# A routed expert layer: result planes of 1,792 token rows, a last stage of 14 columns, old rows added in the expert tiles

## The chip, the cores and the metric

The kernel runs on one core of a Trainium2 chip. The metric is the device time of one execution in microseconds (us). The kernel before takes 446.76 us (median of 3 runs, 446.66 to 447.35).

## What is computed

One decoder block with three sub-layers, each followed by a residual sum and a LayerNorm (eps 1e-5, no affine part). `x` is (32, 56, 128): 32 sequences of 56 tokens, 1,792 tokens of 128 numbers, all fp32. The context is (32, 1500, 128).

```python
x = layernorm(x + attention(x))            # 16 heads, random-feature (softmax-free) attention
x = layernorm(x + cross(x, ctx_1024))      # similarity to 1500 context rows, softmax, weighted sums, one projection
x = layernorm(x + ffn(x))                  # the part that matters here:

h = gelu(layernorm_k(x @ Wr1 + br1) * ln_scale + ln_bias)      # router, 64 hidden units
probs = softmax(h @ Wr2 + br2)                                 # 8 experts
top2 probabilities, divided by their sum  -> expert_mask       # two gates for each token, sum 1
for e in range(8):
    x1, x2 = split(x @ W1[e] + b1[e])                          # 128 -> 2 x 512
    output += ((x1 * gelu(x2)) @ W2[e] + b2[e]) * expert_mask[:, :, e]
```

The reference runs all eight experts over all tokens. The kernel runs each token only through its two.

## The kernel before

**Layout.** Two sequences form a pair, and there are 16 pairs (PAIRS). In SBUF a token of sequence b of pair t lies in partition b*64 + i, column t, for i below 56. So a column holds 112 tokens and 16 empty partitions, and the 1,792 tokens take 16 columns of 128 numbers.

**Stages.** Self attention (to about 96 us of the profiled execution), cross attention over the pairs (to about 268 us), the head of the last layer: second LayerNorm, which leaves its rows in `x2`, router, and routing tables (to about 317 us), the expert tiles (to about 423 us), and the last stage (to the end). Each engine has its own written-out program; semaphores are the only order between them. SyncE (SP) issues nearly all plain DMAs in program order, GpSimd (POOL) the indirect ones.

**Tables.** The two choices of every token, 3,584 in all, are sorted by expert and cut into KT = 35 tiles of 128 rows, each of one expert. `gidx` and `sidx` hold for every slot of a tile which row it reads and writes; `eki` holds the expert of each tile. They come out of one-hot matrix products (`which`, `what`, L1227) and a few short VectorE steps (L1687 to L1693), with `line1` (partition number plus 1) as one factor.

**Rows in DRAM.** `x2_rows` (x2d) has 2 * 2,048 rows of 128 + 8 numbers: each token of `x2` twice, once for each choice, with its eight gates behind. Row number p*32 + c*16 + t belongs to partition p, choice c, column t, so that empty partitions have rows too. SP stores `x2` by two DMAs of 128 partitions (L483) and the gates by two more (L486). `expert_rows` (yd) takes the results under the same numbering; its rows of empty partitions are zeroed by two DMAs early on.

**Expert tiles.** For tile k GpSimd gathers 128 rows into `xg[:, r]` (L630), a ring of RING = 4. TensorE turns them (L1236), ScalarE copies them to `xgT` (L871), TensorE multiplies by the first weights (L1246, 16 matmul records a tile), ScalarE makes the gelus (L883), VectorE the products (`gated`, L1707), TensorE multiplies by the second weights (`down`, L1256, 8 records). VectorE adds the bias (`yb`, L1717) and multiplies by the gate (`ys`, L1721); GpSimd scatters `ys` to `expert_rows` (L638), six tiles behind its gather. VectorE also copies half of the next tile's first weights (L1698) and its gates (L1725). The order of VectorE in the body of tile k is: weights of k+1, gates of k+1, result of k-2, products of k. TensorE's is: turn k+1, first product of k, `down` of k-1.

**Loops.** `tiles()` (L18) writes out the first tiles, puts the middle ones in a hardware loop whose body is `ring` tiles long, and writes out the rest. TensorE and VectorE call it with ring 4 and head 4 for the first 34 tiles: 4 tiles written out, 6 turns of a 4-tile body (tiles 4 to 27), 6 written out, and tile 34 by itself. ScalarE has a body of 2.

**Last stage.** When all scatters have landed, SP issues eight loads (L494), two (one for each choice) for each of four groups of four columns, into `wide`. GpSimd adds the first plane to `x2` (L653), VectorE the second (L1753), then VectorE makes the statistics (L1756, L1353), ScalarE a square root (L717), VectorE its reciprocal and a shift (L1375, L1763), and the normalised rows are written by ScalarE (L908) and partly by VectorE (L1767), in `last_stats` and `last_norm`. VectorE's order is stats 0, stats 1, norm 0, stats 2, norm 1, stats 3, norm 2, norm 3; ScalarE's is root 0, root 1, rows 0, root 2, rows 1, root 3, rows 2, rows 3. SP stores each group by two DMAs of 56 partitions with runs of 512 B (L501).

Of the kernel before, what the change touches and what calls it, by code (L numbers as in the profile page):

```python
# [13 lines left out]
P = 128  # L14
# [17 lines left out]
def before(t, n):  # L32

    return isinstance(t, int) and t < n
# [7 lines left out]
def build(nc, a, out):  # L42
# [23 lines left out]
    RING = 4  # L66
    yd = nc.dram_tensor("expert_rows", (2 * NT, D), F32, kind="Internal").ap()
    x2d = nc.dram_tensor("x2_rows", (2 * NT, D + E), F32, kind="Internal").ap()

    with ExitStack() as ctx:  # L70
# [20 lines left out]
        eps6 = sb("eps6", [P, 1])  # L91
        zero = sb("zero", [P, P])
# [127 lines left out]
        ys = sb("ys", [P, RING, P])  # L220
# [86 lines left out]
        d_zeroed = sem("d_zeroed")  # L307
# [57 lines left out]
        scattered = [sem(f"scattered{i}") for i in range(RING)]  # L365
        sums_loaded = [[sem(f"sums_loaded{i}_{q}") for q in range(PAIRS // QT)] for i in range(2)]
        o_first_sum = sem("o_first_sum")
# [5 lines left out]
        def rows_here(q):  # L373

            return 1 if q < PAIRS // QT - 2 else 2
# [44 lines left out]
        POOL_CONSTS = 17  # L420
# [5 lines left out]
        def _(sp):  # L426
# [41 lines left out]
            for b in range(2):  # L468
                pads = slice(b * HALF + T, (b + 1) * HALF)
                sp.dma_start(yd.rearrange("(p n) d -> p n d", p=P)[pads],  # L470
                             zero[pads].unsqueeze(1).broadcast_to([HALF - T, 2 * PAIRS, D])).then_inc(d_zeroed, 16)
# [13 lines left out]
            for c in range(2):  # L485
                sp.dma_start(rows2[:, c, :, D:], gates[:, 0]).then_inc(d_gates_stored, 16)  # L486

            sp.wait_ge(d_zeroed, 32)
            for r in range(RING):
                sp.wait_ge(scattered[r], 16 * ((KT - r + RING - 1) // RING))  # L490
            for q in range(PAIRS // QT):
                part = slice(q * QT, (q + 1) * QT)
                for i in range(2):
                    sp.dma_start(wide[:, i, part],  # L494
                                 yd.rearrange("(p c t) d -> p c t d", p=P, c=2)[:, i, part]).then_inc(sums_loaded[i][q], 16)
            for q in range(PAIRS // QT):
                part = slice(q * QT, (q + 1) * QT)
                sp.wait_ge(o_rows_act, q + 1)
                sp.wait_ge(o_rows_dve, q + 1)
                for b in range(2):  # L500
                    sp.dma_start(out.rearrange("(t b) i d -> b i t d", b=2)[b][:, part],  # L501
                                 wide[b * HALF:b * HALF + T, 0, part]).then_inc(o_stored, 16)
            sp.wait_ge(o_stored, 32 * (PAIRS // QT))

        @block.gpsimd
        def _(pool):
# [24 lines left out]
            pool.memset(eps5[:, :], 1e-5).then_inc(pool_consts, 1)  # L531
            pool.memset(one[:, :], 1.0).then_inc(pool_consts, 1)
# [7 lines left out]
            pool.iota(line1[:, :], [[0, 1]], base=1, channel_multiplier=1,  # L540
                      allow_small_or_imprecise_dtypes=True).then_inc(pool_consts, 1)
            pool.wait_ge(pool_consts, 16)
# [79 lines left out]
            top_row = pool.to_reg(2 * NT - 1)  # L622
            LAG = 6

            def gather(k):
                r = k % RING
                if k >= RING:
                    pool.wait_ge(f_rows_turned, k - RING + 1)
                    pool.wait_ge(f_gates_kept, k - RING + 1)
                pool.indirect_dma_start(xg[:, r], None, x2d, bass.IndirectOffsetOnAxis(ap=gidx[:, k:k + 1], axis=0),  # L630
                                        bounds_check=top_row, oob_is_err=False).then_inc(gathered[r], 16)

            def scatter(k):
                r = k % RING
# [7 lines left out]
            pool.wait_ge(d_rows_stored, 32)  # L642
            pool.wait_ge(d_gates_stored, 32)
# [5 lines left out]

            for q in range(PAIRS // QT):  # L650
                part = slice(q * QT, (q + 1) * QT)
                pool.wait_ge(sums_loaded[0][q], 16)
                pool.tensor_tensor(x2[:, part], x2[:, part], wide[:, 0, part], ALU.add).then_inc(o_first_sum, 1)  # L653

        @block.scalar
        def _(act):
# [58 lines left out]
            def deviations(n, first, end):  # L715
                act.wait_ge(ln_moments, n)
                act.activation(rstd[:, first:end], mv[:, first:end, 1], ACT.Sqrt, bias=eps5[:, :]).then_inc(ln_deviation, 1)  # L717
# [186 lines left out]
            def last_rows(q):  # L904

                act.wait_ge(ln_shift, q + 5)
                for t in range(q * QT + rows_here(q), (q + 1) * QT):
# [3 lines left out]
            deviations(5, 0, QT)  # L911
            for q in range(1, PAIRS // QT):
                deviations(q + 5, q * QT, (q + 1) * QT)
                last_rows(q - 1)
            last_rows(PAIRS // QT - 1)

        @block.tensor
        def _(pe):
# [312 lines left out]
            def turn_rows(k, r):  # L1231
                u = r % 2
                pe.wait_ge(gathered[r], 4 * (k - r) + 16)
# [37 lines left out]
            tiles(pe, KT - 1, RING, expert_tile)  # L1271
# [4 lines left out]
        def _(dve):  # L1276
# [363 lines left out]
            link(dve.tensor_scalar(pw[:, 3], pw[:, 1], 1.0, None, ALU.add))  # L1640
# [46 lines left out]
            link(dve.tensor_scalar(slot_token[:, :], table[:, 0], -1.0, float(2 * PAIRS), ALU.add, ALU.mult))  # L1687
            link(dve.tensor_tensor(slot_token[:, :], slot_token[:, :], table[:, 1], ALU.add))
# [23 lines left out]
            def result(k, r, e):  # L1712
                u = r % 2
                dve.wait_ge(f_result, k + 1)
                if not before(k, 2):
                    dve.wait_ge(f_scaled, k - 1)
                dve.tensor_tensor(yb[:, u], PS[:, 6 + u, 0:P], b2b[:, e, :], ALU.add).then_inc(f_biased, 1)  # L1717
                dve.wait_ge(f_biased, k + 1)
                if not before(k, RING):
                    dve.wait_ge(scattered[r], 4 * (k - r))  # L1720
                dve.tensor_scalar(ys[:, r], yb[:, u], gk[:, bass.ds(k * E + e, 1)], None, ALU.mult).then_inc(f_scaled, 1)  # L1721

            def keep_gates(k, r):
                dve.wait_ge(gathered[r], 4 * (k - r) + 16)
                dve.tensor_copy(gk[:, bass.ds(k * E, E)], xg[:, r, D:]).then_inc(f_gates_kept, 1)  # L1725
# [17 lines left out]
            tiles(dve, KT - 1, RING, expert_tile)  # L1743
# [5 lines left out]
            def last_stats(q):  # L1749
                part = slice(q * QT, (q + 1) * QT)  # L1750
# [7 lines left out]
                moments(q * QT, (q + 1) * QT).then_inc(ln_moments, 1)  # L1758

            def last_norm(q):  # L1760
                part = slice(q * QT, (q + 1) * QT)
                inverse_deviations(q + 5, q * QT, (q + 1) * QT)
# [3 lines left out]
                for t in range(q * QT, q * QT + rows_here(q)):  # L1766
                    last = dve.tensor_scalar(wide[:, 0, t], x2[:, t], mv[:, t, 0:1], rstd[:, t:t + 1], ALU.subtract,  # L1767
                                             ALU.mult)
                last.then_inc(o_rows_dve, 1)

            last_stats(0)
            for q in range(1, PAIRS // QT):
                last_stats(q)
                last_norm(q - 1)
            last_norm(PAIRS // QT - 1)


# [27 lines left out]
```

## Time and profile before

| what | value |
|---|---|
| median of 3 runs | 446.76 us |
| the profiled execution's own time | 446.7 us |
| its span, first to last instruction | 445.0 us |
| granted TensorE clock, mean | 0.93 |
| TensorE busy | 381.7 us |
| VectorE busy | 314.7 us |
| ScalarE busy | 225.8 us |
| GpSimd busy | 137.8 us |

The span is 1.7 us shorter than the execution's own time, and the execution is 0.06 us from the median. All times below are positions in this span. Busy time does not count waits, register work or the issuing of DMAs. A share of the clock of 1.0 is 2.4 GHz, 0.5 is 1.2 GHz.

### The profile page before, as it was taken

The page shows a single profiled execution, that of the slowest core. Times are in us where ns is not written, and L with a number is a line of the kernel's source. Part 1 is how long each engine was busy: PE and PEld are TensorE (multiplying, and loading weights), DVE is VectorE, ACT ScalarE, POOL GpSimd, SP SyncE. Part 2 cuts the span into 40 slices and gives each one's busy share as a digit, 9 for nine tenths or more (in the row PEclk, how much of TensorE's full clock was granted, in tenths as well). Part 3 has the DMA queues.
Part 4 walks back from the last instruction along what each step waited for, and adds up shares of the span by engine and source line. Part 5 has one row for each costly group of instructions (what it writes and reads, how often), then busy time and mean ns, then how long its engine had stood idle before and what let it go on. Part 6 is the DMA issues. An engine that isn't in the chain of part 4 may idle for free.

```text
span 445.0 us, 10341 instructions
## 1 busy us (share of the span) xinstructions
PE 381.7 (86%) x3237; PEld 301.5 (68%) x3238; DVE 314.7 (71%) x990; ACT 225.8 (51%) x585; POOL 137.8 (31%) x189
## 2 busy tenths in 40 slices
PE   8999999989999999999999898351499999999900
PEld 4566666557788877888876565240499999999800
DVE  3899999967856677666675347679367777777736
ACT  3555555525455554455553415443266666666504
POOL 4233211200010000110001030306737677777341
PEclk9999999999999999999999999555599999999965
DMA  5999920000555666556630330701111111112053
GB/s 126 212 247 226 375 85 1 0 2 1 140 141 160 182 159 187 148 141 152 186 80 1 91 100 0 186 5 12 29 29 42 46 46 46 49 39 52 16 187 85
DMA packets 33972, 44.64 MB, mean 100 GB/s; under 512 B 12650, under 2 KB 26733, under 8 KB 33932
## 3 DMA queue, kind: packets, MB, share of 16 engines
q1 hardware_dynamic: 31548, 39.78, 34.7%
q0 software_dynamic: 2240, 4.28, 4.0%
q8 instruction: 22, 0.36, 0.4%
q14 instruction: 18, 0.15, 0.1%
q10 hardware_dynamic: 144, 0.07, 0.1%
HBM read 38.74 MB, written 5.70 MB: 100 GB/s over the span
## 4 chain that ended last, share of the span: by engine, by line
PE 72%; DVE 16%; issue 4%; POOL 3%; ACT 3%; DMA 2%; DVEq 0%; ACTq 0%; SPq 0%; POOLq 0%
PE PS L1246 14%; PE PS L1063 10%; PE PS L1013 9%; PE PS L1041 9%; PE PS L1256 7%; PE PS L1025 5%; PE PS L988 3%; PE PS L1132 2%; PE PS L944 2%; DVE mx L1333 2%; POOL turned L619 2%; PE PS L979 1%; DVE phi L1344 1%; PE PS L955 1%; PE PS L937 1%
## 5 line engine op out<-in xcount | busy, mean ns | idle before, releaser
L1246 PE MATMUL PS<-xgT,arena 128*128 128x128 f32 x560 | 70.5, 281 | 0.0
L1246 PEld LDWEIGHTS PS<-xgT,arena 128*128 128x128 f32 x560 | 67.7, 198 | 0.0
L742 ACT ACTIVATE mid<-PS,nm 128x500 f32<-128x500 f32 x48 | 31.9, 673 | 51.8 <-DVE nm L1418 51.8
L1405 DVE COPY turned<-PS 128x500 f32<-128x500 f32 x48 | 32.5, 677 | 35.3 <-PE PS L1013 34.6
L1013 PE MATMUL PS<-ident,arena 125*128 125x125 f32 x384 | 51.5, 275 | 1.4 <-DVE turned L1405 0.7
L1041 PEld LDWEIGHTS PS<-arena,mid 125*64 125x64 f32 x768 | 43.0, 137 | 8.4 <-issue 8.3
L1013 PEld LDWEIGHTS PS<-ident,arena 125*128 125x128 f32 x384 | 41.3, 141 | 6.9 <-issue 3.2
L883 ACT ACTIVATE turned<-PS,b1c 128x128 f32<-128x128 f32 x140 | 39.9, 367 | 11.7 <-PE PS L1246 10.5
L573 POOL TENSOR_TENSOR rm_all<-rs,nm 128x1 f32<-128x1 f32 x16 | 3.7, 231 | 135.6 <-DVE nm L1418 135.6
L1041 PE MATMUL PS<-arena,mid 125*64 125x128 f32 x768 | 44.7, 273 | 0.0
L1707 DVE SCALAR_TENSOR_TENSOR turned<-PS,b1c,turned 128x128 f32<-128x128 f32 x140 | 39.4, 344 | 7.4 <-PE PS L1246 3.9
L1063 PE MATMUL PS<-turned,xw 128*64 128x500 f32 x192 | 43.8, 591 | 1.0 <-issue 1.0
L638 POOL DMA_INDIRECT expert_rows<-ys,sidx x35 | 35.4, 1011 | 25.4 <-DVE ys L1721 23.3
L630 POOL DMA_INDIRECT xg<-x_rows,gidx x35 | 36.1, 1032 | 14.6 <-issue 10.1
L1256 PE MATMUL PS<-arena,turned 128*128 x280 | 38.0, 279 | 1.2 <-DVE turned L1707 1.0
L1256 PEld LDWEIGHTS PS<-arena,turned 128*128 128x128 f32 x280 | 34.0, 192 | 2.5 <-issue 2.5
L548 POOL TENSOR_TENSOR phi<-phi,eps 128x512 f32<-128x512 f32 x16 | 16.6, 1039 | 61.1 <-ACT phi L666 61.1
L1411 DVE TENSOR_REDUCE m<-PS 128x1 f32<-128x500 f32 x48 | 32.5, 678 | 4.1 <-PE PS L1063 3.4
L728 ACT ACTIVATE turned<-PS 128x500 f32<-128x500 f32 x48 | 28.3, 589 | 9.6 <-PE PS L1013 9.5
L988 PE MATMUL PS<-wfeat,wide 128*128 128x512 f32 x64 | 30.5, 599 | 1.1 <-DVE phi L1344 1.1
L1025 PE MATMUL PS<-ident,mid 128*125 128x128 f32 x192 | 26.7, 275 | 0.7 <-DVE mid L1424 0.7
L1063 PEld LDWEIGHTS PS<-turned,xw 128*64 128x64 f32 x192 | 12.5, 136 | 21.1 <-issue 21.0
(227 smaller groups left out, 675.4 us busy)
## 6 DMA issues: line engine op xcount, KB each, us to landing
arena<-in_ctx SPq DMA_DIRECT2D x32, 672.0 KB
w1s<-in_L_ffn_W SPq DMA_DIRECT2D x8, 512.0 KB, 7.4
arena<-in_ctx SPq DMA_DIRECT2D x32, 78.0 KB
arena<-in_L_ffn_W SPq DMA_DIRECT2D x8, 256.0 KB, 4.8
x_rows<-xnT SPq DMA_DIRECT2D x2, 1024.0 KB, 7.0
wide<-expert_rows SPq DMA_DIRECT2D x8, 256.0 KB, 4.8
wide<-in_x SPq DMA_DIRECT2D x2, 448.0 KB
out<-wide SPq DMA_DIRECT2D x8, 112.0 KB
```

The source lines that it names most:

```text
L630: pool.indirect_dma_start(xg[:, r], None, x2d, bass.IndirectOffsetOnAxis(ap=gidx[:, k:k + 1], axis=0), bounds_check=top_row, oob_is_err=Fa ...
L638: pool.indirect_dma_start(yd, bass.IndirectOffsetOnAxis(ap=sidx[:, k:k + 1], axis=0), ys[:, r], None, bounds_check=top_row, oob_is_err=Fal ...
L883: last = act.activation(g2[:, u, c * P:(c + 1) * P], PS[:, 2 + 2 * u, c * P:(c + 1) * P], ACT.Gelu_apprx_tanh, bias=b1c[:, bass.ds(e * 2 * ...
L988: pe.matmul(psF[:, i * HM:(i + 1) * HM], xT[:, t], wfeat[:, i, :], start=True, stop=True).then_inc(done, 1)
L1013: last = pe.transpose(psC[:, g % 2, c * JP:(c + 1) * JP], cx[0:JP, k, g // 3, (g % 3) * CG + c], ident[0:JP, 0:JP])
L1025: last = pe.transpose(psE[0:JP, g % 2, c * P:(c + 1) * P], ex[:, j:j + JP], ident[:, :])
L1041: last = pe.matmul(psO[b * HALF:(b + 1) * HALF], etT[0:JP, g, c, b * HALF:(b + 1) * HALF], cx[0:JP, k, b, g * CG + c], start=(g == 0 and c ...
L1063: last = pe.matmul(psS[b * HALF:(b + 1) * HALF, g], xw[:, u, b * HALF:(b + 1) * HALF], cxT[:, u, b, g * W:(g + 1) * W], start=True, stop=True)
L1246: last = pe.matmul(PS[:, 1 + 2 * u + half, c * P:(c + 1) * P], w1t[:, u, half * F + c * P:half * F + (c + 1) * P], xgT[:, u], start=True, ...
L1256: last = pe.matmul(PS[:, 6 + u, 0:P], gg[:, u, f * P:(f + 1) * P], w2s[:, e, f, :], start=(f == 0), stop=(f == FT - 1))
L1405: dve.tensor_copy(cxT[:, u, g // 3, g % 3 * W:(g % 3 + 1) * W], psC[:, 1]).then_inc(b_ctx_odd, 1)
L1707: last = dve.scalar_tensor_tensor(out=gg[:, u, part], in0=PS[:, 1 + 2 * u, part], scalar=b1c[:, bass.ds(e * 2 * FT + c, 1)], in1=g2[:, u, ...
```

## The change

Result rows are numbered by token: row c*1792 + (the token's place in the output) instead of c, column and partition. What follows from it, and what goes with it:

- `x2_rows` and `expert_rows` have 3,584 rows. `x2` is stored by four DMAs of 56 partitions instead of two of 128, the gates likewise. The zeroing of `expert_rows` is gone. `line1`, `slot_token` and `top_row` follow the numbering, by one more memset and one more iota on GpSimd at the start.
- The gathered old row is added in the expert tile: `ys = yb * gate + xg[:, 0:128]`, one `scalar_tensor_tensor` in place of the `tensor_scalar`. As each token has two such rows, the sum of both planes holds the old row twice; so the gates are doubled, and the last norm takes four times the epsilon. `xg` must live until then: its ring grows to RING = 8, and the gather waits on `f_scaled` instead of `f_gates_kept`. `ys` keeps a ring of 4 (OUT_RING).
- TensorE's and VectorE's `tiles()` get ring 8 and head 8: 8 tiles written out, 2 turns of an 8-tile body, 10 written out, and tile 34.
- The last stage loads the planes as 14 full columns of 128 partitions, in six DMAs (columns 0 to 3, 4 to 8, 9 to 13, for each choice). One VectorE sum of the two planes replaces GpSimd's and VectorE's sums. The groups are 4, 4, 4 and 2 columns. ScalarE writes all rows but one column, which VectorE does. Each group is stored by one DMA of 128 partitions.

```diff
-    RING = 4
-    yd = nc.dram_tensor("expert_rows", (2 * NT, D), F32, kind="Internal").ap()
-    x2d = nc.dram_tensor("x2_rows", (2 * NT, D + E), F32, kind="Internal").ap()
+    RING = 8
+    OUT_RING = 4
+    TOKENS = B * T
+    PARTS = [(0, 4), (4, 9), (9, FULL)]
+    GROUPS = [(0, 4), (4, 8), (8, 12), (12, FULL)]
+    yd = nc.dram_tensor("expert_rows", (2 * TOKENS, D), F32, kind="Internal").ap()
+    x2d = nc.dram_tensor("x2_rows", (2 * TOKENS, D + E), F32, kind="Internal").ap()
...
-            return 1 if q < PAIRS // QT - 2 else 2
+            return 1 if q == len(GROUPS) - 1 else 0
...
-                sp.dma_start(yd.rearrange("(p n) d -> p n d", p=P)[pads],
-                             zero[pads].unsqueeze(1).broadcast_to([HALF - T, 2 * PAIRS, D])).then_inc(d_zeroed, 16)
...
-            rows2 = x2d.rearrange("(p c t) d -> p c t d", p=P, c=2)
-            for c in range(2):
-                sp.dma_start(rows2[:, c, :, 0:D], x2[:, :, :]).then_inc(d_rows_stored, 16)
+            rows2 = x2d.rearrange("(c t b i) d -> b c i t d", c=2, t=PAIRS, b=2)
+            for b in range(2):
+                for c in range(2):
+                    sp.dma_start(rows2[b, c, :, :, 0:D], x2[b * HALF:b * HALF + T, :, :]).then_inc(d_rows_stored, 16)
...
+            for n, (first, end) in enumerate(PARTS):
                 for i in range(2):
+                    sp.dma_start(wide[:, i, first:end],
+                                 yd.rearrange("(c p n) d -> p c n d", c=2, p=P)[:, i, first:end]).then_inc(sums_loaded[n], 16)
+            out_rows = out.rearrange("b i d -> (b i) d").rearrange("(p n) d -> p n d", p=P)
+            for q, (first, end) in enumerate(GROUPS):
                 sp.wait_ge(o_rows_act, q + 1)
+                if rows_here(q):
+                    sp.wait_ge(o_rows_dve, sum(1 for n in range(q + 1) if rows_here(n)))
+                sp.dma_start(out_rows[:, first:end], wide[:, 0, first:end]).then_inc(o_stored, 16)
...
                 if k >= RING:
                     pool.wait_ge(f_rows_turned, k - RING + 1)
-                    pool.wait_ge(f_gates_kept, k - RING + 1)
+                    pool.wait_ge(f_scaled, k - RING + 1)
...
-            for q in range(PAIRS // QT):
-                part = slice(q * QT, (q + 1) * QT)
-                pool.wait_ge(sums_loaded[0][q], 16)
-                pool.tensor_tensor(x2[:, part], x2[:, part], wide[:, 0, part], ALU.add).then_inc(o_first_sum, 1)
...
-            tiles(pe, KT - 1, RING, expert_tile)
+            tiles(pe, KT - 1, RING, expert_tile, head=RING)
...
-            link(dve.tensor_scalar(pw[:, 3], pw[:, 1], 1.0, None, ALU.add))
+            link(dve.tensor_scalar(pw[:, 3], pw[:, 1], 1.0, 0.5, ALU.add, ALU.mult))
...
-                dve.tensor_scalar(ys[:, r], yb[:, u], gk[:, bass.ds(k * E + e, 1)], None, ALU.mult).then_inc(f_scaled, 1)
+                dve.scalar_tensor_tensor(out=ys[:, o], in0=yb[:, u], scalar=gk[:, bass.ds(k * E + e, 1)],
+                                         in1=xg[:, r, 0:D], op0=ALU.mult, op1=ALU.add).then_inc(f_scaled, 1)
...
-            tiles(dve, KT - 1, RING, expert_tile)
+            tiles(dve, KT - 1, RING, expert_tile, head=RING)
...
-                dve.wait_ge(o_first_sum, q + 1)
-                dve.wait_ge(sums_loaded[1][q], 16)
-                dve.tensor_tensor(x2[:, part], x2[:, part], wide[:, 1, part], ALU.add).then_inc(o_sum, 1)
-                dve.wait_ge(o_sum, q + 1)
-                for t in range(q * QT, (q + 1) * QT):
+                first, end = GROUPS[q]
+                for n, (a, z) in enumerate(PARTS):
+                    if a < end and z > first:
+                        dve.wait_ge(sums_loaded[n], 32)
+                part = slice(first, end)
+                link(dve.tensor_tensor(x2[:, part], wide[:, 0, part], wide[:, 1, part], ALU.add))
+                for t in range(first, end):
                     last = dve.bn_stats(st[:, t], x2[:, t])
```

## Rows read from the trace of the kernel before

**Rows 1.** The span in 40 slices: tenths of TensorE busy, of its granted clock.
```profile
PE   8999999989999999999999898351499999999900
PEclk9999999999999999999999999555599999999965
```
**Rows 2.** The chain that ended last, 425 us on: start us, us, what.
```profile
425.99 2.89 DMA wide<-expert_rows
...
430.25 0.70 DVE xnT L1753
...
441.59 0.39 ACTq L70
```
**Rows 3.** The same chain, expert tiles: two `down` at turns, two first products written out.
```profile
336.72 1.15 PE PS L1256 x8
...
394.26 1.15 PE PS L1256 x8
...
403.94 1.79 PE PS L1246 x16
...
415.09 1.79 PE PS L1246 x16
```
**Rows 4.** Timelines of VectorE and TensorE: start us, us, engine, line, operation, tiles.
```profile
335.46 1.12 DVE L1707 SCALAR_TENSOR_TENSOR turned<-PS,b1c,turned 128x128 f32<-128x128 f32 x4
...
414.75 1.13 DVE L1707 SCALAR_TENSOR_TENSOR turned<-PS,b1c,turned 128x128 f32<-128x128 f32 x4 [0.15 <-ACT turned L883]
...
416.72 0.50 PE L1256 MATMUL PS<-arena,turned 128*128 x3
```
**Rows 5.** Groups of VectorE by shape: busy us, mean ns, idle before.
```profile
L1721 DVE TENSOR_SCALAR ys<-yb,gk 128x128 f32<-128x128 f32 x35 | 11.7, 335 | 7.3 <-DVE yb L1717 5.8
...
L1391 DVE SCALAR_TENSOR_TENSOR term_products<-xn,w_b 128x128 f32<-128x128 f32 x16 | 5.6, 348 | 1.9
```
**Rows 6.** SP's loads by line: first to second issue, then fourth; landing behind each pair.
```profile
L494 SPq DMA_DIRECT2D wide<-expert_rows x2: 333/382/432, 426.0 to 426.4; - x2
DMA to landing us min/median/max: 2.9/3.2/3.5
...
L494 SPq DMA_DIRECT2D wide<-expert_rows x2: 432/432/433, 426.8 to 427.3; - x2
DMA to landing us min/median/max: 4.0/4.4/4.8
```
**Rows 7.** Timeline of the last stage, all engines, columns as in the timeline above.
```profile
432.21 0.69 DVE L1753 TENSOR_TENSOR xnT<-xnT,wide 128x512 f32<-128x512 f32 x1
...
432.78 2.60 POOL L653 TENSOR_TENSOR xnT<-xnT,wide 128x512 f32<-128x512 f32 x2 [0.60 <-DMA wide<-expert_rows]
...
434.32 1.08 DVE L1763 SCALAR_TENSOR_TENSOR shift<-mv,rstd 128x4 f32<-128x4 f32 x1
...
437.67 0.16 DVE L1763 SCALAR_TENSOR_TENSOR shift<-mv,rstd 128x4 f32<-128x4 f32 x1
...
440.04 0.30 ACT L717 ACTIVATE rstd<-mv,eps 128x4 f32<-128x4 f32 x1 [0.92 <-DVE mv L1353]
...
440.30 1.67 ACT L908 ACTIVATE wide<-xnT,shift,rstd 128x128 f32<-128x128 f32 x4
```
**Rows 8.** One us of the last stores: busy of each engine, clock, DMA share, GB/s.
```profile
443.00:444.00 1.00, 0.00 (x0) 0.00 (x0) 0.00 (x0) 0.00 (x0) 0.00 (x0) 0.50 0.87 231
```
**Rows 9.** SP's last two stores by line: ns min/median/max of issuing, first and last issue.
```profile
L501 SPq DMA_DIRECT2D out<-wide x2: 387/412/438, 442.1 to 442.5; - x2
```
**Rows 10.** Timeline ahead of the expert tiles: the gates' stores, the first gather.
```profile
301.25 1.32 SPq L486 DMA_DIRECT2D x_rows<-gates  x2
...
314.94 1.26 POOL L630 DMA_INDIRECT xg<-x_rows,gidx  x1 [1.75 <-DVE gidx L1689]
```
**Rows 11.** The smaller instruction queue, whole span: packets, MB, share of 16 engines' time.
```profile
q14 instruction: 18, 0.15, 0.1%
```
**Rows 12.** The same queue, 340 to 394 us, five turns of the loops.
```profile
q14 instruction: 1, 0.01, 0.1%
```

More of the change, by code:

```diff
@@ L364, in build @@
         gathered = [sem(f"gathered{i}") for i in range(RING)]
-        scattered = [sem(f"scattered{i}") for i in range(RING)]
-        sums_loaded = [[sem(f"sums_loaded{i}_{q}") for q in range(PAIRS // QT)] for i in range(2)]
-        o_first_sum = sem("o_first_sum")
+        scattered = [sem(f"scattered{i}") for i in range(OUT_RING)]
+        sums_loaded = [sem(f"sums_loaded{n}") for n in range(len(PARTS))]
         chain = sem("chain")
@@ L484, in _ @@
             sp.wait_ge(r_gates, 1)
[L485 to L490, printed above, removed]
-            for q in range(PAIRS // QT):
-                part = slice(q * QT, (q + 1) * QT)
+            for b in range(2):
+                for c in range(2):
+                    sp.dma_start(rows2[b, c, :, :, D:], gates[b * HALF:b * HALF + T, 0]).then_inc(d_gates_stored, 16)
@@ L493, in _ @@
+            for r in range(OUT_RING):
+                sp.wait_ge(scattered[r], 16 * ((KT - r + OUT_RING - 1) // OUT_RING))
+            for n, (first, end) in enumerate(PARTS):
                 for i in range(2):
[L494 to L497, printed above, removed]
+                    sp.dma_start(wide[:, i, first:end],
+                                 yd.rearrange("(c p n) d -> p c n d", c=2, p=P)[:, i, first:end]).then_inc(sums_loaded[n], 16)
@@ L531, in _ @@
             pool.memset(eps5[:, :], 1e-5).then_inc(pool_consts, 1)
+            pool.memset(eps5x4[:, :], 4e-5).then_inc(pool_consts, 1)
             pool.memset(one[:, :], 1.0).then_inc(pool_consts, 1)
@@ L539, in _ @@
                       allow_small_or_imprecise_dtypes=True).then_inc(pool_consts, 1)
-            pool.iota(line1[:, :], [[0, 1]], base=1, channel_multiplier=1,
-                      allow_small_or_imprecise_dtypes=True).then_inc(pool_consts, 1)
-            pool.wait_ge(pool_consts, 16)
+            for b in range(2):
+                pool.wait_ge(pool_consts, 16 + b)
+                pool.iota(line1[b * HALF:(b + 1) * HALF, :], [[0, 1]], base=1 + b * T, channel_multiplier=1,
+                          allow_small_or_imprecise_dtypes=True).then_inc(pool_consts, 1)
+            pool.wait_ge(pool_consts, 18)
             pool.affine_select(out=below[:, :], in_=below[:, :], compare_op=ALU.is_ge, fill=0.0, base=-1,
@@ L713, in ready_table, with deviations @@
                 act.activation(spare[:, :], eps6[:, :], function)
-            def deviations(n, first, end):
+            def deviations(n, first, end, eps=eps5):
                 act.wait_ge(ln_moments, n)
-                act.activation(rstd[:, first:end], mv[:, first:end, 1], ACT.Sqrt, bias=eps5[:, :]).then_inc(ln_deviation, 1)
+                act.activation(rstd[:, first:end], mv[:, first:end, 1], ACT.Sqrt, bias=eps[:, :]).then_inc(ln_deviation, 1)
             def turned_x(p):
@@ L904, in last_rows @@
             def last_rows(q):
+                first, end = GROUPS[q]
                 act.wait_ge(ln_shift, q + 5)
-                for t in range(q * QT + rows_here(q), (q + 1) * QT):
+                for t in range(first + rows_here(q), end):
                     last = act.activation(wide[:, 0, t], x2[:, t], ACT.Identity, bias=shift[:, t:t + 1], scale=rstd[:, t:t + 1])
                 last.then_inc(o_rows_act, 1)
-            deviations(5, 0, QT)
-            for q in range(1, PAIRS // QT):
-                deviations(q + 5, q * QT, (q + 1) * QT)
+            deviations(5, *GROUPS[0], eps5x4)
+            for q in range(1, len(GROUPS)):
+                deviations(q + 5, *GROUPS[q], eps5x4)
                 last_rows(q - 1)
-            last_rows(PAIRS // QT - 1)
+            last_rows(len(GROUPS) - 1)
         @block.tensor
@@ L1718, in result @@
                 dve.wait_ge(f_biased, k + 1)
-                if not before(k, RING):
-                    dve.wait_ge(scattered[r], 4 * (k - r))
-                dve.tensor_scalar(ys[:, r], yb[:, u], gk[:, bass.ds(k * E + e, 1)], None, ALU.mult).then_inc(f_scaled, 1)
+                o = r % OUT_RING
+                if not before(k, OUT_RING):
+                    dve.wait_ge(scattered[o], 4 * (k - o))
+                dve.scalar_tensor_tensor(out=ys[:, o], in0=yb[:, u], scalar=gk[:, bass.ds(k * E + e, 1)],
+                                         in1=xg[:, r, 0:D], op0=ALU.mult, op1=ALU.add).then_inc(f_scaled, 1)
             def keep_gates(k, r):
-                dve.wait_ge(gathered[r], 4 * (k - r) + 16)
+                dve.wait_ge(gathered[r], 2 * (k - r) + 16)
                 dve.tensor_copy(gk[:, bass.ds(k * E, E)], xg[:, r, D:]).then_inc(f_gates_kept, 1)
@@ L1749, in last_stats @@
             def last_stats(q):
-                part = slice(q * QT, (q + 1) * QT)
-                dve.wait_ge(o_first_sum, q + 1)
-                dve.wait_ge(sums_loaded[1][q], 16)
-                dve.tensor_tensor(x2[:, part], x2[:, part], wide[:, 1, part], ALU.add).then_inc(o_sum, 1)
-                dve.wait_ge(o_sum, q + 1)
-                for t in range(q * QT, (q + 1) * QT):
+                first, end = GROUPS[q]
+                for n, (a, z) in enumerate(PARTS):
[4 more added lines that the diff above has]
+                for t in range(first, end):
                     last = dve.bn_stats(st[:, t], x2[:, t])
                 link(last)
-                moments(q * QT, (q + 1) * QT).then_inc(ln_moments, 1)
+                moments(first, end).then_inc(ln_moments, 1)
             def last_norm(q):
-                part = slice(q * QT, (q + 1) * QT)
-                inverse_deviations(q + 5, q * QT, (q + 1) * QT)
+                first, end = GROUPS[q]
+                part = slice(first, end)
+                inverse_deviations(q + 5, first, end)
                 dve.scalar_tensor_tensor(out=shift[:, part], in0=mv[:, part, 0], scalar=-1.0, in1=rstd[:, part],
                                          op0=ALU.mult, op1=ALU.mult).then_inc(ln_shift, 1)
[L1766 to L1769, printed above, removed]
+                for t in range(first, first + rows_here(q)):
+                    dve.tensor_scalar(wide[:, 0, t], x2[:, t], mv[:, t, 0:1], rstd[:, t:t + 1], ALU.subtract,
+                                      ALU.mult).then_inc(o_rows_dve, 1)
             last_stats(0)
-            for q in range(1, PAIRS // QT):
+            for q in range(1, len(GROUPS)):
                 last_stats(q)
                 last_norm(q - 1)
-            last_norm(PAIRS // QT - 1)
+            last_norm(len(GROUPS) - 1)
 def kernel(**inputs):
```

30 lines of the change are left out of this document (11 added, 19 removed).

## The prediction

> **What bounds the kernel now.** I read the slices first, to see which engine is full where. TensorE is at nine tenths or more nearly everywhere up to 423 us, with one hole of about 40 us in the routing (slices 26 to 29) and nothing in the last two slices [rows 1]. Then the chain that ended last, for the two places that the change touches: in the expert tiles it is TensorE's two products and little else [rows 3]; behind them it is one thing after the other, the loads, VectorE's passes, ScalarE's rows, the stores [rows 2, 7]. The timelines then say, inside these two stretches, who was late by how much [rows 4, 7]. The granted clock is at full in the tiles and half in the routing and at the end [rows 1]; in the tiles TensorE has no hole that the change could close or open, so I take the clock as it is. All sums are against the profiled execution, 446.7 us with a span of 445.0, which is 0.06 us from the median.
>
> **Expert tiles: the loops.** Six of the 35 `down` products stand in the chain with 1.15 us, the first at 336.72 and the last at 394.26, one in each turn of the loop; so a turn of four tiles takes 57.54 / 5 = 11.51 us. Written out, four tiles take 415.09 - 403.94 = 11.15 us [rows 3]. A turn therefore costs 0.36 us that the same tiles written out don't. The timelines say why: in the first body of a turn VectorE's products end at 336.58, 0.14 us before the `down` that needs them; written out they end at 415.88, 0.84 us before theirs at 416.72 [rows 4]. VectorE, not TensorE, pays for the turn, and its margin of 0.84 us isn't enough. The change leaves two turns of six: 4 x 0.36 = -1.4 us. Bounds: 0, if an 8-tile body has its late place twice, and -2.2, if the two turns left are hidden as well.
>
> **Expert tiles: the rest.** `ys` becomes a `scalar_tensor_tensor` with two tensors in SBUF. The nearest row of that form and size has a mean of 348 ns against 335 of the `tensor_scalar` [rows 5]. Some 0.01 us a tile lies in VectorE's margin of 0.84; if that cover were gone it would be 35 x 0.013 = 0.5 us. The last tile's is on the path, at 0.01. The gather's new wait (`f_scaled` of k-8) has always been met: GpSimd's scatter just ahead of it, of tile k-7, waited for a later one. Behind it only GpSimd's own next gathers and scatters queue. The ring of `ys` stays 4, so VectorE's wait for old scatters is the same. I take 0.
>
> **Before the tiles.** SP issues four stores of `x2` and four of gates instead of two and two. The two gate stores take 1.32 us to issue from 301.25, so four at most 2.7, done at 304; the first gather goes at 314.94, when the index comes from VectorE [rows 10]. 11 us of cover; without it the cost would be the 1.3 us of two more issues. The zeroing's removal frees two small transfers that nobody waits for. GpSimd's extra memset and iota come at the start, ahead of its first wait, in time that is idle. Halving rides on an operation that exists. All 0.
>
> One rule of the Trainium skill speaks against the stores: DMA: Bandwidth & Descriptors, section "Why a DMA increments its semaphore by 16 and not by 1", says that a plain DMA is cut over the largest number of engines up to 16 that divides its outer dimension, so 56 partitions go over 14. The trace agrees: the old output stores, 56 partitions each, keep 0.87 of the engines busy [rows 8], which is 14/16. By it the stores of `x2` get slower by an eighth under their cover, and the output stores, now of 128 partitions, get 16; the sum is the same.
>
> **Last stage, the loads.** The first load goes at 425.99, behind the last scatter [rows 2]; this distance stays. The first two loads (256 KB each) land at 428.9 and 426.4 + 3.5 = 429.9; the fourth, 1,024 KB in all, at 427.3 + 4.8 = 432.1 [rows 6]; the fifth, 1,280 KB, at 432.8, when GpSimd's idle wait for it ends [rows 7]. New loads: 256, 256, 320, 320, 320, 320 KB. By the same bytes per time the first part is there at 429.9, the second (1,152 KB) at 432.4, the third (1,792 KB) at about 434.1.
>
> **Last stage, the engines.** VectorE takes 432.21 - 430.25 = 1.96 us for a group of four (sum, statistics, averages) [rows 2, 7], and with one two-plane sum it is the same operation. GpSimd's sums go, 1.25 us of the chain at its start, and with them a stall: the shift at 434.32 takes 1.08 us, to the moment when GpSimd's pair of sums ends (435.38), while the same shift later takes 0.16 [rows 7]. So a norm without rows costs VectorE some 0.35. Then: stats 0 from 429.9 to 431.9. Stats 1 waits for part two: 432.45 to 434.4; here a transfer is late in GpSimd's place. Norm 0 to 434.75, stats 2 to 436.7, norm 1 to 437.05, stats 3 (two columns, 1.1) to 438.15. ScalarE takes 1.67 / 4 = 0.42 us a row and 0.30 for a root [rows 7]. Rows 0 run from 434.75 to 436.45; root 2; rows 1 from 437.05 to 438.75; root 3 to 439.05; rows 2 to 440.75; the last single row to 441.17. ScalarE, with four rows of a group in place of two or three, is what is late now. Before, it ended at 441.59 + 0.39 = 441.98 [rows 2]: -0.8 us.
>
> **Last stage, the stores.** Before, the last of two stores was issued at 442.5 and the span ended 2.5 us later [rows 9]. Now one store follows the last rows, at 441.3, with 128 KB: -0.4 us more, the issue that is left out. End at 443.8: the last stage gives -1.2 us. Bounds: if the loads run from the first byte as fast as between the fourth and the fifth (256 KB in 0.7 us), part one is there at 429.6 and part two at 431.2, before VectorE wants it, stats 1 ends 0.9 earlier and the stage gives -2.1; if they are a fifth slower than before, 0.
>
> **The sum.** -1.4 - 1.2 = -2.6 us: 446.7 - 2.6 = 444.1 us.
>
> **Rivals.**
> *The loads speed up.* Their rows lie in DRAM 7 KB from partition to partition instead of 16 KB, in longer runs (2 and 2.5 KB). At the rate of the bound just given the stage gives 0.9 us more: 443.2. Against it: the old transfer had the same pattern early and late and yet was slow early, so that the pattern isn't obviously its limit.
> *The longer loop doesn't stay in the instruction buffer.* Instructions come by transfers of 0.15 MB / 18 = 8 KB on the queue of the smaller streams [rows 11], and over five turns there is one [rows 12]: the 4-tile bodies stay. A body of 8 is twice as long. If VectorE's jump back has to fetch, there is one such jump (two turns). Its price: a load here takes 2.9 us to land when nothing is before it [rows 6]; less VectorE's margin of 0.84 that is 2.1 us, once: 446.2, no difference.
> The Trainium skill, Runtime: NRT & Kernel Launch, section "Instruction fetch mechanics", has such a rule: a taken branch to a page outside the current two-page window must wait for the fetch. No run here shows it yet, and over five turns the trace shows no such wait; it would give the 446.2 above.
> *VectorE is late in every tile of the long body* (the slower side). In a loop the wait values and addresses are worked out in registers. In the 4-tile body only the first tile pays. If from the fifth tile on the values have to be worked out anew, every tile of the 16 in the loop pays what the first pays now, 0.36: 5.8 us against today's 6 x 0.36 = 2.2, and the sum is +3.6 - 1.2 = +2.4: 449.1. It decides against the change once more than about 9 of the 16 tiles pay (9 x 0.36 = 2.2 + 1.2). For it: VectorE's margin in the later bodies of a turn is also smaller than written out. Against it: three of four tiles of today's body pay nothing.
> *The change does not do what it says.* If turns cost the same however they are arranged, and only the last stage acts: 445.5, still faster.
>
> **How the numbers follow.** Forecast (444.1, with its bounds, the case of the last stage alone included) 0.62; loads speed up (443.2) 0.15; instruction fetch (446.2) 0.14; late in every tile (449.1) 0.05; something of the last stage's new order that costs as much as it gives 0.04. A difference under 0.2% (0.9 us) can hardly be told from none in this kernel. Faster: 0.62 + 0.15 and a share of the fetch case, 0.80. Same: 0.13. Slower: 0.07. The range from 442.6 to 446.2 takes in the bounds of both terms but for their far ends together, and the fetch case, and leaves out the late tiles.
>
> **What would show it.** In the chain of the changed kernel only two `down` of 1.15 us, 11.15 us for four tiles elsewhere, and the last scatter some 1.4 us earlier. VectorE's sum starting about 3.9 us after the first load is issued, its second one waiting for a load; no GpSimd operation beside it and no shift of 1 us; ScalarE's rows back to back at the end; end of the span 17.8 us after the first load instead of 19.0. Wrong: a gap on VectorE some 2 to 3 us long in the middle of the tiles with an instruction packet in it; `down` of 1.15 us in most loop tiles; the last rows ending as late behind the loads as before.

## The result and the profile after

The changed kernel takes 442.17 us (median of 5 runs, 441.26 to 443.03), the kernel before 446.76 (445.86 to 447.42): a ratio of 0.9894, 95% interval 0.9873 to 0.9916, or 4.6 us less. I had forecast 2.6 us less, 444.1, and a range from 442.6 to 446.2. The direction was right, the size and the range were not. The two profiled executions stand further apart than the medians, 445.0 and 439.8 us of span.

The chain that ended last, in the expert tiles of the changed kernel (start us, us, what). These rows answer [rows 3]:

```profile
366.63 1.79 PE PS L1242 x16
368.42 0.99 PE PS L1252 x8
...
389.06 1.79 PE PS L1242 x16
...
400.22 1.79 PE PS L1242 x16
```

Four tiles take 400.22 - 389.06 = 11.16 us, as before where they were written out. In the whole chain of tiles only two groups of `down` products stand above 0.89 us, those of the first two bodies of the second long turn, with 0.99 and 0.91. None has 1.15.

The timeline of its last stage, all engines (start us, us, engine, line, operation, tiles, idle before and its releaser). These rows answer [rows 2, 6, 7]:

```profile
422.34 2.73 SPq L493 DMA_DIRECT2D wide<-expert_rows  x6
425.72 0.69 DVE L1753 TENSOR_TENSOR xnT<-wide 128x512 f32<-128x512 f32 x1 [5.89 <-DMA wide<-expert_rows]
...
429.10 0.69 DVE L1753 TENSOR_TENSOR xnT<-wide 128x512 f32<-128x512 f32 x1 [1.36 <-DMA wide<-expert_rows]
...
431.21 0.16 DVE L1763 SCALAR_TENSOR_TENSOR shift<-mv,rstd 128x4 f32<-128x4 f32 x1
431.29 0.69 DVE L1753 TENSOR_TENSOR xnT<-wide 128x512 f32<-128x512 f32 x1
...
433.59 1.65 ACT L904 ACTIVATE wide<-xnT,shift,rstd 128x128 f32<-128x128 f32 x4
...
435.33 2.02 ACT L904 ACTIVATE wide<-xnT,shift,rstd 128x128 f32<-128x128 f32 x5
```

The order is the forecast one. VectorE's sums begin 3.4, 6.8, 8.95 and 11.1 us behind the first load's issue (forecast: 3.9, 6.5, 8.8, 11.1). The second one waits 1.36 us for its load. Its third and fourth wait for nothing, no shift takes 1 us, and ScalarE writes its last nine rows with one break of 0.09 us. From the first load's issue to the end of the span it is 17.5 us (forecast: 17.8).

So in this profile both parts look nearly as forecast, and yet the span is 5.2 us shorter. I took both profiles apart at the same instructions.

| stretch, us | before | after | difference |
|---|---|---|---|
| start to the first feature product (L988, after L984) | 7.72 | 6.48 | -1.24 |
| from there to the first gather | 307.22 | 307.38 | +0.16 |
| first gather to the turn of the fourth tile's rows | 11.34 | 10.66 | -0.68 |
| that turn to the turn of the last tile's rows | 88.54 | 86.58 | -1.96 |
| last turn to the first load's issue | 11.17 | 11.24 | +0.07 |
| first load's issue to the end of the span | 19.0 | 17.5 | -1.55 |

Two differences, -1.24 and -0.68, lie where the change has no part that matters, and where the granted clock of TensorE rises from half to full. Windows from 320 to 325 us, before and then after (length, five engines' busy time with instructions, granted clock, DMA share, GB/s):

```profile
320.00:325.00 5.00, 5.00 (x28) 5.00 (x28) 1.61 (x6) 2.51 (x8) 2.12 (x3) 0.57 0.24 47
```
```profile
320.00:325.00 5.00, 5.00 (x40) 5.00 (x39) 2.17 (x9) 3.25 (x11) 2.35 (x3) 0.83 0.24 42
```

With 0.5 before the rise and 1.0 behind it, a mean of 0.57 over these 5 us is a rise at 324.3 us and one of 0.83 a rise at 321.7; TensorE runs 28 products in the one and 40 in the other. In the same way the clock of the start rises at 6.8 us before and at 4.3 after.

### The profile page after: what moved, and what is told of

It is laid out like the page before. It is cut to its first block, busy times and chain, and to the rows that moved or that the text cites. A ratio compares the mean times of both kernels' runs of the same rounds, so it can differ in the third digit from the quotient of the medians.

```text
span 439.8 us, 10249 instructions
## 1 busy us (share of the span) xinstructions
PE 378.2 (86%) x3237; PEld 299.6 (68%) x3238; DVE 312.0 (71%) x981; ACT 227.0 (52%) x588; POOL 135.4 (31%) x187
## 4 chain that ended last, share of the span: by engine, by line
PE 70%; DVE 15%; DMA 4%; issue 4%; ACT 3%; POOL 3%; SPq 1%; DVEq 0%; ACTq 0%; POOLq 0%
PE PS L1242 14%; PE PS L1059 9%; PE PS L1009 9%; PE PS L1037 8%; PE PS L1252 7%; PE PS L1021 4%; PE PS L984 4%; PE PS L1128 2%; PE PS L940 2%; DVE mx L1329 2%; POOL turned L620 2%; DMA arena<-in_ctx 2%; PE PS L975 1%; DVE phi L1340 1%; DMA wide<-expert_rows 1%
## 5 line engine op out<-in xcount | busy, mean ns | idle before, releaser
L631 POOL DMA_INDIRECT xg<-x_rows,gidx x35 | 37.9, 1083 | 12.1 <-issue 10.4
L984 PE MATMUL PS<-wfeat,wide 128*128 128x512 f32 x64 | 30.5, 599 | 1.1 <-DVE phi L1340 1.1
```

Source lines behind the costliest of these rows:

```text
L984: pe.matmul(psF[:, i * HM:(i + 1) * HM], xT[:, t], wfeat[:, i, :], start=True, stop=True).then_inc(done, 1)
```

## Experiments

### The same two kernels again

> The kernel before, unchanged. In the two profiles the changed kernel is 1.2 us ahead at the first feature product (6.5 us against 7.7) and gains another 0.7 us in the second expert tile, both where the granted TensorE clock rises from half to full (4.25 against 6.83 us, 321.68 against 324.27 us). Theory A, these 1.9 us are the moment at which the clock rises, which differs from execution to execution: this run's profile shows the first feature product and the second tile moved together with the rise, and the median is that of the kernel before, ratio 1.000 within 0.002. Theory B, they belong to the change: the rise stands at 6.8 us and 324.3 us again, and the first feature product at 7.7.

> The changed kernel, unchanged, beside the others on one chip. Theory A (clock rises at chance moments): median 4 to 4.6 us under the kernel before; the profile has its first feature product and its second tile where its own rise allows, somewhere between the two profiles seen so far. By steps that the profiles share, the change itself gives 2.0 us (turns) and 1.5 us (last stage), so 3.5 us, ratio 0.992; theory B (all of the 5.2 us between the profiles is the change): 5.2 us, ratio 0.988.

The kernel before against itself: ratio 1.0008 (0.9990 to 1.0026), median 447.0 of 12 runs. The changed kernel: 442.14 (6 runs), ratio 0.9898 (0.9869 to 0.9927), 4.4 us less than the 446.58 of the kernel before on that chip. Their windows of 320 to 325 us, the kernel before first:

```profile
320.00:325.00 5.00, 5.00 (x25) 5.00 (x25) 1.42 (x5) 2.73 (x8) 2.47 (x3) 0.50 0.25 51
```
```profile
320.00:325.00 5.00, 5.00 (x29) 5.00 (x29) 1.61 (x6) 2.55 (x9) 2.99 (x3) 0.60 0.28 57
```

This time the rise comes after 325 us in the one and at 324.0 in the other. The stretches behind it follow, whatever the kernel: first feature product at 8.09 and 7.40 us, from the first gather to the fourth tile 11.56 and 11.41. All fourteen profiles of this study lie in that order, save neighbours less than 0.1 us apart, from 6.40 us with a rise at 4.2 to 8.09 with a rise at 7.6. The rise does not follow TensorE's work. Its first ten products (of zeros) start at 1.13 and end at 3.6 us in all fourteen, and the next one starts at 3.4 to 3.75: earliest, at 3.43, in the second profile of the changed kernel, which has its rise only at 6.5. These next products stand 0.85 us apart at the half clock and 0.43 at the full one. The two rises move together, the second 317.4 us behind the first in each of the fourteen. Theory A holds: up to about 1.7 us at the start and 0.9 at the tiles belong to the moment of the rise, not to the kernel. 1.9 of the 5.2 us between my two profiles were chance.

### The loops alone

```diff
-            tiles(pe, KT - 1, RING, expert_tile)
+            tiles(pe, KT - 1, 2 * RING, lambda k, r: expert_tile(k, r % RING), head=2 * RING)
...
-            tiles(dve, KT - 1, RING, expert_tile)
+            tiles(dve, KT - 1, 2 * RING, lambda k, r: expert_tile(k, r % RING), head=2 * RING)
```

> The kernel before with only the two tile loops changed: 8 tiles written out, 2 turns of an 8-tile body, 10 written out; all rings, waits and the last stage as before. Theory 'turns' (each turn of the short body costs 0.33 to 0.36 us, and long turns cost at most the same): between -1.4 us (long turns cost as much) and -2.0 us (they cost nothing, as the profile of the changed kernel shows), ratio 0.9955 to 0.997. Rival 'ring' (it is the longer ring of gathered rows, not the loop, that freed VectorE): 0, ratio 1.000.

444.64 us (12 runs) against 446.58: ratio 0.9951 (0.9931 to 0.9970), -1.9 us. From the fourth to the last turn of rows it takes 86.63 us, against 88.54 and 88.47 of the kernel before. So it is the loop, not the ring of gathered rows. The ring theory falls. The timelines of TensorE say by how much the first tile of a turn is late, first in the kernel before (first short turn), then here (second long turn):

```profile
333.76 1.06 PE L1256 MATMUL PS<-arena,turned 128*128 x8
...
336.72 1.15 PE L1256 MATMUL PS<-arena,turned 128*128 x8
```
```profile
366.49 1.06 PE L1256 MATMUL PS<-arena,turned 128*128 x8
...
369.29 1.15 PE L1256 MATMUL PS<-arena,turned 128*128 x8
```

A written-out tile follows the one before by 2.79 us (11.15 / 4). By that the short turn's `down` at 336.72 is 0.17 us late, and the long turn's at 369.29 about on time. In both VectorE's products end 0.14 us before it. Here it is this line:

```profile
368.02 1.13 DVE L1707 SCALAR_TENSOR_TENSOR turned<-PS,b1c,turned 128x128 f32<-128x128 f32 x4
```

So VectorE comes last in both, but in the long body just in time. The `down` of the next tile stands 0.1 us late here, where in the short body it was 0.3. Nor is it the jump back that costs in the short body: the first of the six turns, into which no jump leads, pays 0.33 us like the others.

### All tiles written out, before and after

Both have `head=KT - 1` in the two calls of `tiles()`.

> The changed kernel with all 34 tiles written out on TensorE and VectorE, no loop there. If the two long turns cost nothing (the profile of the changed kernel has 2.79 us a tile throughout and one down product 0.1 us late): 0 against the changed kernel, ratio as that of after_again. If they still cost 0.33 us each or a fetch: 0.7 us or more faster. If written-out code were slower to fetch: slower, with packets of instructions and gaps beside them.

> The kernel before with all 34 tiles written out on TensorE and VectorE. Theory 'turns': from the fourth turn of gathered rows to the last one 86.5 us instead of 88.5, as in the kernel with written-out tiles behind the change. Its last stage is the fourth profile of the old one: 19.0 to 20.0 us from the first load's issue to the end, if what the profile before showed (19.0) was its short end; 19.0 again if not.

After the change: 442.62 us, ratio 0.9914 (0.9889 to 0.9940) beside 442.14 and 0.9898 of the looped one, no difference that can be told; its tiles take 86.46 us against 86.57. Before the change, in one execution: 86.46 against 88.5. So the six short turns cost 2.0 us in all, the two long ones 0.1. And its last stage is the fourth of the old form. The four of them take 19.0, 20.0, 19.4 and 20.0 us, the four of the changed kernel's form 17.5, 17.2, 16.9 and 17.0 (the last from the run with the short ring, below). Behind the start of VectorE's second sum they hardly vary: 12.6 to 12.8 us in the four old ones, 10.7 in each of the four new. What varies lies ahead of it, where loads are waited for. The runs below are read by this length too.

### The loads

> The changed kernel with only the first plane of the results loaded, three loads instead of six, and the sum made of that plane twice; so the second choice of each token is missing from the result. Times behind the first load's issue. Theory 'the loads set the pace of the first half': VectorE's sums, at 3.4, 6.2 to 6.8, 8.3 to 9.0 and 10.5 to 11.1 us in the changed kernel, stand at 2.8, 4.8, 7.1 and 9.3, back to back, and the end comes at 15.6 instead of 16.8 to 17.4. Rival 'VectorE and ScalarE set it': the first sum 0.6 sooner, the rest with it, end at 16.5.

The second sum waits for nothing. Its timeline:

```profile
423.92 1.29 SPq L493 DMA_DIRECT2D wide<-expert_rows  x3
426.73 0.69 DVE L1753 TENSOR_TENSOR xnT<-wide 128x512 f32<-128x512 f32 x1 [5.31 <-DMA wide<-expert_rows]
...
428.66 0.66 DVE L1753 TENSOR_TENSOR xnT<-wide 128x512 f32<-128x512 f32 x1
```

The sums stand at 2.8, 4.7, 6.9 and 9.1 us, the end at 15.4, again 10.7 behind the second sum: the loads set the pace of the first half in the changed kernel, by 1.4 to 2 us. In the kernel before they do so too, and unevenly. There GpSimd's second sum began 4.9, 6.0, 5.5 and 6.1 us behind the first load. In the profile my prediction stood on it was the earliest of the four. The second profile of the kernel before, GpSimd and then VectorE:

```profile
432.50 1.26 POOL L653 TENSOR_TENSOR xnT<-xnT,wide 128x512 f32<-128x512 f32 x1 [1.63 <-DMA wide<-expert_rows]
434.35 2.57 POOL L653 TENSOR_TENSOR xnT<-xnT,wide 128x512 f32<-128x512 f32 x2 [0.59 <-DMA wide<-expert_rows]
```
```profile
435.90 1.04 DVE L1763 SCALAR_TENSOR_TENSOR shift<-mv,rstd 128x4 f32<-128x4 f32 x1
```

Here GpSimd waits 1.63 us for a load, and VectorE 0.88 us for GpSimd. In [rows 7] VectorE's second sum came without a wait.

> The changed kernel with its six loads cut as columns 0 to 3, 4 to 7 and 8 to 13 instead of 0 to 3, 4 to 8 and 9 to 13. Theory 'the loads are late': in three profiles of the changed kernel VectorE's second sum waits for the second pair of loads and starts 6.2 to 6.8 us behind the first load's issue, 0.8 to 1.4 us after VectorE was free. With 1,024 KB instead of 1,152 KB ahead of it, it starts about 0.4 us sooner, and the end comes 0.3 to 0.5 us sooner, if the third pair is there in time. Rival 'ScalarE is late' (its rows set the end whatever VectorE does): 0.

442.11 us, ratio 0.9882 (0.9850 to 0.9914), not to be told from the changed kernel. The second sum did start earlier, at 5.7 us. But the third pair, now of 384 KB each, landed late: the third sum began at 8.7 us, where it stood before, and the end came at 17.2. In this profile the wait moved by one group. That need not be the cut: in `better` below, with the same loads, the third sum began at 8.0 us without a wait.

### GpSimd's part

```diff
+            for q, (first, end) in enumerate(GROUPS):
...
+                pool.tensor_tensor(x2[:, part], wide[:, 0, part], wide[:, 1, part], ALU.add).then_inc(o_sum, 1)
...
-                link(dve.tensor_tensor(x2[:, part], wide[:, 0, part], wide[:, 1, part], ALU.add))
+                dve.wait_ge(o_sum, q + 1)
```

> The changed kernel with the sums of the two planes made by GpSimd (one for each group) and not by VectorE. Theory 'GpSimd's sum costs at the start and holds VectorE up': GpSimd's 1.26 us for VectorE's 0.69 at the first group is +0.6 us, and where a GpSimd sum lies beside VectorE's short operation on two SBUF operands that operation takes 1 us instead of 0.16, as in the kernel before; together 0.6 to 1.5 us slower than the changed kernel. Rival 'the loads hide it' (the second pair lands so late that all before it is free): 0.6 or less, and VectorE, with 0.7 less a group to do, may be faster: -0.5 to +0.3.

442.92 us, ratio 0.9898 (0.9868 to 0.9928); last stage 17.4 us. The rival held: behind the start of the second sum it is 10.9 us against 10.7, so GpSimd's sums cost some 0.2 us, and the loads hide the first of them. This time only one shift was held up, to 0.29 us. In all five profiles with GpSimd's sums (0.29 here, 0.94 to 1.08 in the old form) the held-up shift ends 0.02 us behind the sum that GpSimd has under way, as above (435.90 + 1.04 against 434.35 + 2.57); how much of that sum is left when the shift begins is its length.

### The last rows and stores

> The changed kernel with VectorE writing 1, 1, 2 and 1 rows of the four groups (before the change it wrote 1, 1, 2, 2; the changed kernel has 0, 0, 0, 1). If handing VectorE's rows to ScalarE was part of the gain: the end comes 0.3 us or more later behind the first load than in the changed kernel. If, as my timeline had it, ScalarE is what is late at the end: 0.3 to 0.6 us sooner.

In its one execution the end comes at 16.7 us, 0.2 to 0.8 sooner than in the four new profiles, and ScalarE's last row starts at 13.8 us against 13.9 to 14.5. Behind the start of the second sum, with the loads left out, it is 10.1 us against 10.7. ScalarE's rows are what is late at the end; handing it all of them was not a source of the gain.

> The changed kernel with each group stored by two DMAs of 64 partitions instead of one of 128, as the kernel before had two of 56. My step priced the second issue at 0.4 us at the end: from the last row's start to the end of the span 3.3 us instead of 2.9. Rival 'the landing decides': 2.9 again.

From the last row's start to the end of the span it takes 4.4 us against 2.9, not the 3.3 of my step. SP's stores by line:

```profile
L502 SPq DMA_DIRECT2D out<-wide x8: 466/574/599, 434.0 to 439.7; - x8
```

The issue of 64 partitions takes SP 574 ns, that of 128 partitions in the changed kernel 351, that of 56 in the kernel before about 410 [rows 9]. With two for each group they queue up at the end.

### The ring

```diff
-    RING = 8
+    RING = 4
```

> The changed kernel with RING = 4: the gather of tile k then waits for the scaled result of k-4 instead of k-8, and the loops are the short ones again, six turns. My step said that the new wait on the scaled result costs nothing, because with the ring of 8 it is always met. Theory 'it is the ring that hides it': ys of k-4 stands some 2 us into tile k-2, the gather takes 0.3 + 2.6 to 3.6 us more, and the turn of k is due at the start of tile k-1: each tile then takes 5 to 6 us instead of 2.79, 70 to 100 us in all. Rival 'the ring isn't needed, it came for the loop': only the turns come back, +2.0 us.

512.99 us (one run), 71 us more. Its waits between 340 and 480 us (engine, line, releaser: us in total, times, longest):

```profile
POOL xg L631 <- DVE ys L1718: 77.3, 29, 4.5
```

The gather waits for `ys` 29 times, and TensorE for the gather 22 times, 40.1 us in total. My "0" for the new wait was right only because the ring went from 4 to 8 with it. Adding the old row in the tile costs a longer ring, and the longer ring brought the longer loop body.

### A version that beats both

As `parts4`, and VectorE writes two rows of the third group and both of the fourth (`return (0, 0, 2, 2)[q]`), ScalarE none of the fourth.

> As parts4, and VectorE writes the first two rows of the third group and both of the fourth; ScalarE has two rows less and none of the fourth. Theory 'loads, then ScalarE': in the profiles VectorE is done at 13.3 us behind the first load, ScalarE at 14.9; sharing the rows ends both at about 14, 0.9 us sooner, with the loads' 0.4 some 1.3 us under the changed kernel. Rival 'the stores set the end': each group's store takes 1.9 to 2.0 us to land whoever wrote it, and 256 KB of the third group stand before the last: less than 0.5 us.

440.88 us (6 runs), ratio 0.9855 (0.9826 to 0.9884) to the kernel before; last stage 15.7 us. Beside parts4, which ran next to it, that is 1.2 us less. The intervals of the two ratios overlap, but both stand over the same runs of the kernel before; of the six times of each, five here lie below all six of parts4 and the sixth below five. The changed kernel itself did not run beside them. The stage's 15.7 against 16.9 to 17.5 holds some luck: its third sum did not wait for loads. From the third sum on it takes 7.7 us, parts4 8.5, and that 0.8 is what the rows give. Its timeline:

```profile
434.24 0.86 ACT L907 ACTIVATE wide<-xnT,shift,rstd 128x128 f32<-128x128 f32 x2
...
434.64 0.60 DVE L1769 TENSOR_SCALAR wide<-xnT,mv,rstd 128x128 f32<-128x128 f32 x2
```

Both engines are done at 435.2 us, 13 us behind the first load instead of 15.

## Why the prediction was wrong in size

**The loops: right mechanism, wrong size.** -1.4 forecast, -2.0 measured. The price of a short turn was nearly right (0.33 by the whole stretch, 0.36 forecast). What failed is "the change leaves two turns of six" at full price: the two that are left cost 0.1 us together. I had that as the far bound, -2.2. VectorE comes last at the long turn too, but just in time, where in the short one it was 0.17 us late. Why it is sooner there is open, as no run varied VectorE's order alone.

**Instruction fetch.** The rival fell. The jump back of the long body shows no gap, and its tiles written out gain 0.1 us. The rule of the Trainium skill named with it (Runtime: NRT & Kernel Launch, section "Instruction fetch mechanics") is neither confirmed nor refuted: that the long body's instructions were at hand is all that the runs show.

**Late in every tile.** It fell: only the second turn's first two `down` products stand out.

**The rest of the tiles and the stage ahead.** Forecast 0, measured +0.07 at the last tiles, the longer `ys`, and nothing in front. I had read it wrongly in [rows 5]: the mean of 335 ns mixes 27 operations of 0.29 us and eight of 0.50. The last tile's took 0.29 before and takes 0.35 now, five times my 0.01. In the other tiles it stays under VectorE's margin. The four stores of gates and rows are hidden.

**The loads speeding up.** The first part landed some 0.5 us sooner than forecast, but of the next bytes nothing: 1,152 KB were read by 5.0 to 5.4 us behind the first issue in all four new profiles and by 5.4 to 5.7 in the four old ones. The new order of rows alone does little.

**The last stage: the base was off, and the new stage was summed too long.** -1.2 forecast, -1.55 between the two profiles, -2.4 between the means of four and four (19.6 and 17.15), beyond even my far bound of -2.1. Two terms failed, by some 0.6 us each.

The first is the base. "All sums are against the profiled execution": I took its 19.0 us as the stage before, and it was the shortest of four. Its time was 0.06 us from the median and gave no warning; its last stage was 0.6 us under the mean, its first feature product 0.3 us behind the mean of the fourteen profiles.

The second is the new stage, which I worked out to 17.8 us from operations. Its first half was right, the second sum at 6.5 us against 6.4 in the mean. Behind it I had 11.3 us, and all four new profiles have 10.7. In the profile after, 0.2 of that is two of VectorE's groups (2.19 us each, 2.3 forecast), 0.25 ScalarE's rows and the root between the last two groups of them, which costs 0.09 us there and not 0.30, and 0.2 the stretch from the last row's end to the end of the span (2.4, forecast 2.6). In the microsecond of its last store the DMA engines move 324 GB/s at a share of 0.92; before it was 231 at 0.87 [rows 8].

Where the 2.4 us come from, by the means of the four and four profiles: the second sum starts 0.5 us sooner; from the second to the fourth sum it was 5.7 us and is 4.4, and this is where the norms' rows and the held-up shift were on VectorE; behind the fourth sum it was 7.0 and is 6.3, nearly all of it from the last row's start to the end (3.5, now 2.9). The share of 1.25 us at the start that I gave to GpSimd's first sum was in fact mostly under the loads.

**Sum of the runs.** -2.0 (loops) - 2.4 (last stage) + 0.07 = -4.3 us, against 4.4 and 4.6 between the medians. Nothing of size is left to explain.

**The range** left out the far ends of both terms together (442.4), and both came in near or beyond their far ends. It had no term for what one profile cannot say: the place of the clock's rise and of the loads in the stage before.

## What to carry to other kernels

When a forecast rests on one profile, take the stage that the change replaces from operations as well as from the clock time, and ask which of its waits were on transfers: their lengths here moved a stage by 1 us from one execution to the next while the total stood still. In a loop written for several engines, look for the engine that comes last behind a turn; it need not be the busiest one, and here each short turn cost 0.33 us and a long one 0.05. A buffer that must live longer has to get a longer ring at the same time: here the same edit without it costs 71 us.

## What the runs showed that I had not expected

- The granted clock of TensorE went from 1.2 to 2.4 GHz at a different place in each execution, 4.2 to 7.6 us at the start and 321.6 to 325.0 at the tiles, in one and the same kernel too. That is up to 2.6 us of the total.
- The first megabyte of a burst of loads comes slower than what follows, in both orders of rows. By window of 1 us the changed kernel's rates from 424 to 429 us were 373, 278, 205, 351 and 394 GB/s. Why is open; no run varied it.
- A store of 64 partitions took SP 574 ns to issue, one of 128 partitions and the same length of row 351.
